# VectorE's fifth chunk takes its second operand from SBUF instead of from a PSUM bank

### Which function is being tuned?

```python
x0 = xk = embeddings                      # [2048, 32, 16]
for W in (W0, W1, W2):                    # [32, 32 or 64, 64]
    xk = relu(einsum('bmd,bhd,mhk->bkd', x0, xk, W))
    outs.append(sum(xk, axis=2))
return concatenate(outs, axis=1)          # [2048, 192]
```

### What does the change do?

The `xk1` copy, its semaphore and ScalarE's four calls of it per period are gone. VectorE's fifth chunk waits for `half1` itself and reads it. ScalarE's fill of a `half1` buffer now waits for VectorE's fifth chunk of the stage two before, beside GpSimd's chunks of it. The bank half that held `xk1` stays allocated.

```diff
-        xk1 = last_two[:, 0:BLK]
...
-        xk1_ready = sem("xk1_ready")
...
                     if s == 1:
-                        dve.wait_ge(xk1_ready, w.n(4, big_ord(k) + 1))
+                        dve.wait_ge(half1_ready, w.n(4, big_ord(k) + 1))
...
-                    xk = xk1 if s else xk0[half_of(w, k)][:, :]
+                    xk = half1[:, big_ord(k) % 2, 0:BLK] if s else xk0[half_of(w, k)][:, :]
...
                     act.wait_ge(zp_ready, pool_made(w.back(back), kb))
-                    act.wait_ge(xk1_ready, w.n(4, o - 1))
+                    act.wait_ge(zv_ready, vec_made(w.back(back), kb, half1_chunks()))
                 fill(half1[:, o % 2, :], parity, 1).then_inc(half1_ready, 1)
...
-            def fill_xk1(w, k):
-                o = big_ord(k)
-                act.wait_ge(half1_ready, w.n(4, o + 1))
-                if w.u is not None or 4 * w.tc + o > 0:
-                    kb, back = {1: (5, 1), 3: (1, 0), 4: (3, 0), 5: (4, 0)}[k]
-                    act.wait_ge(zv_ready, vec_made(w.back(back), kb, half1_chunks()))
-                nc.scalar.copy(xk1, half1[:, o % 2, 0:BLK]).then_inc(xk1_ready, 1)
...
                 relu(before, 5)
-                fill_xk1(w, 1)
                 relu(w, 0)
...
                 fill_xk0(w, 3)
-                fill_xk1(w, 3)
                 relu(w, 1)
...
                 fill_xk0(w, 4)
-                fill_xk1(w, 4)
                 relu(w, 3)
                 fill_half1(w, 5)
                 fill_xk0(w, 5)
-                fill_xk1(w, 5)
                 relu(w, 4)
```

More of the change, by code:

```diff
@@ L719, in _ @@
             relu(When(NPERIOD - 1), 5)
-            fill_xk1(end, 1)
             relu(end, 1)
```

### What did one profiled run look like?

The page is one execution under the profiler, slowest core; times in us unless marked ns, Lnnn a source line. Parts: engine busy times, 40 slices in busy tenths (PEclk is TensorE's granted clock), DMA queues, the critical chain, the costliest instruction groups (busy, mean ns, idle before and its releaser), DMA issues.

```text
span 1018.2 us, 16175 instructions
## 1 busy us (share of the span) xinstructions
PE 1010.9 (99%) x4732; PEld 336.8 (33%) x4732; DVE 923.3 (91%) x523; ACT 744.8 (73%) x1255; POOL 888.3 (87%) x225
## 2 busy tenths in 40 slices
PE   8999999999999999999999999999999999999998
PEld 3333333333333333333333333333333333333332
DVE  5899998999989999899989989899898998999986
ACT  3877777777777768778687687786777767777772
POOL 5999979799797997978979788897989979899695
PEclk9999999999999999999999999999999999999999
DMA  9999394793938939298483975919669195792500
GB/s 220 232 233 232 76 226 104 167 215 80 227 85 184 213 88 234 54 206 190 111 186 81 226 169 131 232 37 225 147 157 219 45 227 124 176 200 71 119 0 8
DMA packets 66878, 156.75 MB, mean 154 GB/s; under 512 B 27776, under 2 KB 28160, under 8 KB 66816
## 3 DMA queue, kind: packets, MB, share of 16 engines
q1 hardware_dynamic: 65824, 154.72, 68.1%
q10 hardware_dynamic: 992, 1.44, 0.7%
HBM read 154.53 MB, written 1.57 MB: 153 GB/s over the span
## 4 chain that ended last, share of the span: by engine, by line
PE 98%; ACT 1%; DVE 1%; issue 0%; DVEq 0%
PE acc L760 69%; PE last_two L760 27%; PE acc L792 1%; PE acc L825 1%; DVE zv L478 0%; PE acc L843 0%; ACT xk L592 0%; ACT half L592 0%; PE xk L818 0%; DVE zv L514 0%; ACT act_sb L577 0%; PE last_two L834 0%; DVE zv L509 0%; DVE sums L442 0%; ACT x0rot L670 0%
## 5 line engine op out<-in xcount | busy, mean ns | idle before, releaser
L403 POOL TENSOR_TENSOR zp<-x0rot,half 128x2048 f32<-128x2048 f32 x192 | 871.9, 4579 | 114.1 <-ACT half L592 106.1
L478 DVE TENSOR_TENSOR zv<-x0rot,xk 128x2048 f32<-128x2048 f32 x316 | 709.7, 2280 | 72.7 <-ACT xk L592 59.2
L760 PE MATMUL acc<-zv,w_sb 128*64 128x512 f32 x2160 | 562.7, 592 | 0.2
L760 PE MATMUL acc<-zp,w_sb 128*64 128x512 f32 x1152 | 353.9, 593 | 0.0
L592 ACT COPY half<-act_sb 32x512 f32<-32x512 f32 x504 | 310.6, 616 | 9.4 <-issue 2.2
L760 PEld LDWEIGHTS acc<-zv,w_sb 128*64 128x64 f32 x2160 | 179.7, 137 | 364.2 <-issue 345.5
L592 ACT COPY xk<-act_sb 32x512 f32<-32x512 f32 x504 | 292.6, 581 | 6.4
L760 PE MATMUL last_two<-zv,w_sb 128*64 128x512 f32 x880 | 224.4, 592 | 0.4 <-DVE zv L478 0.4
L478 DVE TENSOR_TENSOR zv<-x0rot,last_two 128x2048 f32<-128x2048 f32 x64 | 146.0, 2281 | 0.0
L760 PEld LDWEIGHTS acc<-zp,w_sb 128*64 128x64 f32 x1152 | 107.0, 137 | 111.0 <-issue 108.4
L577 ACT ACTIVATE act_sb<-acc 128x512 f32<-128x512 f32 x57 | 34.1, 598 | 123.4 <-PE acc L760 98.2
(11 more groups left out here) (43 smaller groups left out, 99.6 us busy)
## 6 DMA issues: line engine op xcount, KB each, us to landing
x0rot<-xt SPq DMA_DIRECT2D x374, 256.0 KB, 8.4
x0rot<-xt SPq DMA_DIRECT2D x256, 128.0 KB, 8.8
x0rep<-xt SPq DMA_DIRECT2D x124, 128.0 KB, 2.8
xj<-xt SPq DMA_DIRECT2D x64, 64.0 KB, 5.1
out<-rows SPq DMA_DIRECT2D x124, 12.0 KB, 8.5
w_sb<-w SPq DMA_DIRECT2D x2, 512.0 KB, 15.0
x0rep<-xt ACTq DMA_DIRECT2D x4, 128.0 KB, 3.8
x0rot<-xt ACTq DMA_DIRECT2D x2, 256.0 KB, 11.4
```

What stands on the lines that cost most here:

```text
L403: i = nc.gpsimd.tensor_tensor(zp[:, z % NZP].rearrange("p a c -> p (a c)").rearrange("p (a c) -> p a c", a=na), x0rot[:, slot, a0:a0 + na, ...
L478: i = nc.vector.tensor_tensor(zv[:, z % NZV].rearrange("p a c -> p (a c)").rearrange("p (a c) -> p a c", a=na), x0rot[:, slot, a:a + na, c ...
L760: last = [nc.tensor.matmul(out[K * blk:K * blk + K, :], lhsT, rhs[blk], start=first, stop=end) for blk in range(2)]
```

### How long did it take before?

| | before |
|---|---|
| time, median of 3 (range) | 1020.18 us (1020.16 to 1020.9) |
| profiled execution: its time, its span | 1020.06 us, 1018.2 us |
| TensorE matmul (PE) busy | 1010.9 us, 99% |
| VectorE (DVE) busy | 923.3 us, 91% |
| GpSimd (POOL) busy | 888.3 us, 87% |
| ScalarE (ACT) busy | 744.8 us, 73% |
| granted clock of TensorE | 0.999 |

### What was predicted before the run?

The prediction took TensorE to bound the kernel; VectorE's waits of 128 us, less 65 us of usable idle time, put 63 us on the end. It forecast 1082 us, 8 times in 10 between 1042 and 1130.

### Did it help?

Slower: a run takes 6.5% more time than it did.

| | before | after |
|---|---|---|
| time, median of 4 runs (range) | 1020.17 us (1019.96 to 1020.9) | 1086.09 us (1085.41 to 1086.6) |
| ratio after / before (95% interval) | | 1.0646 (1.0633 to 1.0659) |
| profiled span | 1018.2 us | 1083.5 us |
| TensorE matmul (PE) busy; idle in the span | 1010.9 us; 7.3 us | 1030.0 us; 53.5 us |
| VectorE (DVE) busy | 923.3 us | 1008.3 us |

What follows compares the result with a forecast made beforehand.

Steps and rivals of the forecast that it cites:

- TensorE bounds the kernel before, so the copies that ScalarE loses gain nothing.: TensorE holds 98% of the chain that ended last; ScalarE's 64 lost copies, 37.8 us in all, gain next to nothing.
- The new wait of the `half1` fill: ScalarE's fill of half1: the chunk it newly waits for is two stages back and long done.
- The two engines exclude each other for a whole instruction.: VectorE's fifth chunk, with two SBUF operands, and a GpSimd chunk reading SBUF exclude each other; no row of before tests it.
- A wait of 2.0 us on average, 128 us for 64 chunks.: VectorE's fifth chunks: GpSimd busy 87% at 4.58 us a chunk gives 0.87 x 4.58 / 2 = 2.0 us each.
- The single case for which a wait of 4.4 us was worked out: Fifth chunk at 528.88, behind GpSimd's at 528.74: finishes at 535.6 instead of 531.2, VectorE's next chunk starts 2.1 us late.
- VectorE can use 65 of its 95 us of idle time.: Of VectorE's 95 us idle, an estimated 30 us (start, end, waits for buffers) is unusable; 65 us offsets its waits.
- 128 - 65 = 63 us forecast: VectorE's waits at the fifth chunks, 128 us, less 65 us of its idle time, leave 63 us on the end.
- GpSimd waits 146 us against 114 us of idle time, at least 32 us on the end.: GpSimd's chunks wait 64 x 2.28 = 146 us for VectorE's fifth chunks; beyond 114 us idle, at least 32 us remains.

### Why the prediction came near, though its terms were off

The main cause of the outcome, 65.9 us more (1020.17 to 1086.09 us), is that VectorE's fifth chunk, once both its operands are in SBUF, and GpSimd's chunks exclude each other. VectorE's products come late, and TensorE, which bounded the kernel, stands idle for 46 us more. The operand alone, with ScalarE's copy and order left as they were, takes the kernel to 1091.26 us; the whole change with a PSUM operand put back takes it to 1020.52 us.

- **TensorE bounds the kernel before, so the copies that ScalarE loses gain nothing.** Right: without the 64 copies, but with the operand in PSUM, the ratio was 1.0005 (0.9996 to 1.0015). The new wait of the `half1` fill cost nothing either.
- **The two engines exclude each other for a whole instruction.** Right, and shown: a fifth chunk that began 0.52 us after a GpSimd chunk ended 2.15 us after that chunk did, 6.16 us in all, and GpSimd's next chunk took 6.60 us instead of 4.53. With GpSimd's multiplications replaced by memsets and a single-column product, all 64 fifth chunks took 2.28 to 2.29 us although memsets ran inside them, while single-column products that met one took up to 2.35 us instead of 0.19. That is what the Trainium skill says in "SBUF — State Buffer", section "Who interferes with whom": VectorE's second SBUF operand contends with a GpSimd instruction that reads SBUF, not with one that only writes it. The trace agrees on both halves.
- **A wait of 2.0 us on average, 128 us for 64 chunks.** This step missed. The measured wait is 3639 - 2281 = 1358 ns, 86.9 us in all. The average took the chunk to start at any moment of GpSimd's work. In the trace the meetings repeat with the periods: 23 of the 64 chunks began ahead of a GpSimd chunk or at most 0.01 us behind it and went first, seven met one at its very end, and all of these 30 took 2.35 us or less, while 19 took more than 5 us. The single case for which a wait of 4.4 us was worked out came out the other way too: that chunk began 0.14 us behind a GpSimd chunk before the change and 0.01 us behind one after it, took 2.29 us, and it was GpSimd's chunk that waited and took 6.70 us.
- **VectorE can use 65 of its 95 us of idle time.** This step missed too, the other way. VectorE was still idle 1083.5 - 1008.3 = 75 us, so it took up only some 20 us. The waits fall on certain stages in lumps of up to 4 us: the stage of the longest regular wait, 3.9 us each time, had no idle time of VectorE ahead of its fifth chunk, before the change or after it, and the idle time lies mostly in the others. The two errors cancel: 128 - 65 = 63 us forecast, 87 - 20 = 67 us measured. The forecast of 1082 us owes its nearness to that, which is luck. Nor does 87 - 20 show by itself that VectorE is what pays, as busy time gained less idle time lost gives the longer span for every engine (for GpSimd 109 - 44 = 65 us); the kernels of the next step show it.
- **GpSimd waits 146 us against 114 us of idle time, at least 32 us on the end.** Missed in both numbers: GpSimd grew by 109 us (94.6 in its chunks, 14 in its other product), less than its idle time, and such a loss still reached the end in part, in stalls of TensorE of up to 1.5 us. VectorE's lateness is the larger price. In the kernel before, extra work of 75.8 us on VectorE alone, in the places where the trace had shown its waits, cost 52.6 us; 107.9 us on GpSimd alone cost 20.4 us; both cost 58.6 us. The remaining 7 of the 65.9 us weren't isolated.
- **A term that the sum lacked: TensorE's clock.** When TensorE had stood still 3.47 us for one fifth chunk, its granted clock averaged 0.72 over the next 6 us. It dipped so behind six of the eleven fifth chunks that took over 6 us. This took about 10 us of TensorE's time. How much of it reaches the end wasn't isolated: executions after the change with a mean clock of 0.987 instead of 0.990, 3 us more of such loss, took 1 us longer. The balance of TensorE: 46 us more idle time (7.3 to 53.5) and 19 us more busy time, of which the clock is about 10; what makes up the other 9 wasn't isolated.

### What carries over to other kernels?

Before an operand of VectorE is moved from PSUM to SBUF to save a copy, so that both its operands lie in SBUF, look at what GpSimd does at that moment: if it reads SBUF, each meeting costs VectorE up to a whole GpSimd instruction, here 4 us for a chunk of 2.28 us, and GpSimd a VectorE one. Take a spread in the durations of one group (2277 to 6369 ns for equal work) as a sign of a wait inside the record, since such a wait shows neither as idle time nor as a semaphore. And an engine's idle time in all isn't slack: 75.8 us of extra work on VectorE met 95 us of idle time, and still 52.6 us reached the end.

### What did the hardware show beyond that?

A waiting VectorE chunk gets in between two GpSimd chunks that follow back to back: GpSimd's chunk at 631.76 us had begun by its record, yet VectorE's ran first, and no fifth chunk took longer than 6.37 us, which is less than one GpSimd chunk (4.5 us) and its own length (2.28 us). When the two began within 0.01 us of each other, six times, VectorE's went first each time, even though recorded as the later one: it took 2.28 to 2.29 us, and GpSimd's 6.70 to 6.73. The length of GpSimd's wait doesn't depend on its own size: a product of one column that took 0.19 us alone took 2.35 us behind a fifth chunk. And some of TensorE's stalls for VectorE were followed by a stretch at the lower clock, and some of the same length were not: five of the eight stalls of 3.2 to 3.5 us were, and one of 2.29 us, but behind the stall of 3.48 us that ended at 237.53 us the clock stayed at 1.00. Stalls of up to 1.5 us for GpSimd, with 20 us lost in all, left the mean clock at 0.999.
